# Values' products by head pair and key tile pair, and an earlier static order, in the attention stages of an eight-core block stack

## Chip, cores and metric

One Trainium2 chip, eight cores, each running the same program. A batch of the input belongs to each pair of cores, and each core of a pair computes it whole. There is no communication between cores. The metric is the device time in microseconds of the slowest core for one execution.

## The reference

The input x has 4 batches of 512 tokens with 128 features. Six blocks follow each other, each with a residual connection (some halved):

```
x = x + 0.5 * ffn0(layernorm(x))       # a causal attention (latent keys, values) and a mixture of 8 experts
x = x + attn0(layernorm(x))            # plain attention, not causal
x = x + 0.5 * ffn0(layernorm(x))       # the first block again, same weights
x = x + 0.5 * ffn1(x)                  # routed attention, top tokens per expert
x = x + attn1(layernorm(x))            # four layers of additive attention
x = x + 0.5 * ffn1(x)
```

The change touches the attentions of the first three. Each has 16 heads of 8 features over 512 tokens:

```
scores = einsum('bqhd,bkhd->bhqk', q, k) / sqrt(8)     # causal: above the diagonal -1e9
a = softmax(scores)
out = einsum('bhqk,bkhd->bqhd', a, v).reshape(B, S, D) @ Wo
```

## The kernel before

`attention` (from L350 on) is called three times: "mla1" (causal), "att" (not causal), "mla2" (causal). The experts' stage stands behind mla1 and mla2; the rest of the program follows. A stage begins when all engines have left the one before (`enter`, `leave`).

Inside a stage the 512 tokens are 4 tiles of 128, and the 16 heads are 8 pairs (p) or 4 quads (g). Queries and keys are kept as sums of three bfloat16 parts, side by side in slots of 64, so that one product of bfloat16 gives a score of float32 quality. The steps of a pair are these:

- `turn_max` (TensorE, L889): transposes of its queries and keys; ScalarE copies them out (`turn_max_out`, L710, L721).
- `max` (TensorE L917; VectorE L810 causal with the mask, L813 else): scores with queries on partitions, 8 a pair, for the row maxima alone. They go through three banks, S1.
- `max_rows` (GpSimd, L626 to L632): the maxima in three parts, into the queries' slots.
- `turn_q` (TensorE L889, VectorE L819): the queries turned again, with the maxima in them.
- `score` (TensorE L941, ScalarE L732): scores with keys on partitions, less the maximum, and the exponential into `probs` in float32. A causal pair has 6 rounds: key tile 0 of either head (512 columns), key tiles 1 and 3 of either (384 + 128), key tile 2 of either (256). A non-causal pair has 8 rounds of 512. Scores and, in a causal stage, turned queries go through three banks, S2, so that a score waits for the exponential of three places before.
- `select` (GpSimd L643, causal alone): zeroes above the diagonal in the probabilities of a round.
- `av` (TensorE, L958): the values' products, by quad and key tile. `v_ones` holds for each head 16 zeros, 8 values, a one and more zeros, 48 columns; a window of 32 columns of it is the stationary operand, probs the moving one, both float32 (two records of the profile for a product). Four heads use the four strips of 32 columns of the array. The window's place puts an even quad in rows 0 to 8 of each 32 and an odd quad in rows 16 to 24 of the same bank, AV. Of the last quad (g = 3, `FINAL`) the queries' first half goes to AV and the second half to another bank, `LAST_AV`.

At a stage's end ScalarE copies the first half of AV (L741) and the second half (L742), VectorE adds `LAST_AV` to the second (L839), and then, by halves: TensorE transposes (L982), VectorE divides by the sums (L825, L828), TensorE transposes back (L988), ScalarE copies (L745), TensorE projects (L995), and VectorE adds into the residual (L847). In a causal stage the residual is y, which GpSimd makes behind its last select: a power (L662), then four tiles (L665); L847 waits for all four (`base_made`). In mla1 GpSimd scales a weight ahead of that (L660).

The order of the work is static. Each step gets a due time in units of an eighth of a pair (the list `timed`, L485 to L512); all steps are sorted by it, and each engine runs its own share of the list in that order, waiting on semaphores. Constants set the due times: `score` how far a pair's scores come behind its maxima, `turn_ahead` how early the next pair is turned, `out_behind` and `out_step` ScalarE's copies of it, `av`, `av_step` the values' products, `last_av` those of the last quad, `av_out` and `turn_o` the copy and the turn of the first two quads (g = 1).

With these constants the end of TensorE's order is, in a causal stage: max(7,3,1), av(2,0), score(6,0), (6,1), (6,2), av(2,1), score(6,3), turn_q(7), av(2,3), score(6,4), (6,5), (7,0), av(2,2), score(7,1), (7,2), (7,3), (7,4), av(3,0), score(7,5), av(3,1), av(3,3), av(3,2). In the non-causal stage: turn_q(7), score(6,6), (6,7), (7,0) to (7,4), av(3,0), score(7,5), (7,6), av(3,1), score(7,7), av(3,2), av(3,3).

`setup` fills constants before mla1, among them `v_ones` (L251, L253, GpSimd). `make_masks` (L274 to L279) runs on GpSimd in mla1.

Of the kernel before, what the change touches and what calls it, by code (L numbers as in the profile page):

```python
# [17 lines left out]
P = 128  # L18
# [122 lines left out]
def open_buffers(nc, ctx, k):  # L141
# [11 lines left out]
    k.centre = sb("centre", [P, P])  # L153
    k.w_qkv_in = sb("w_qkv_in", [P, 3 * D])
# [55 lines left out]
def open_attention(nc, ctx, k):  # L210

    def sb(name, shape, dt=F32):
        return ctx.enter_context(nc.sbuf_tensor(f"attn_{name}", shape, dt))

    k.q_parts = sb("q_parts", [P, NT, H, SLOT], BF16)
    k.k_parts = sb("k_parts", [P, NT, H, SLOT], BF16)
    k.v_ones = sb("v_ones", [P, NT, H, 48])
    k.kT = sb("kT", [P, KEY_BUFS, 2, N], BF16)


def setup(nc, k, a):

    w = k.raw
    with ExitStack() as ctx:
        take = Semaphores(nc, ctx, k)
        consts = take("consts_made")
        with Part(k) as block:
# [17 lines left out]
            def _(pool):  # L245
# [7 lines left out]
                pool.memset(k.v_ones[:, :, :, 16 + HD:17 + HD], 1.0).then_inc(k.ones_made, 1)  # L253
# [16 lines left out]

def make_masks(pool, k):
# [7 lines left out]
    pool.memset(k.q_parts[:, :, :, 51:SLOT], 0.0).then_inc(k.masks_ok, 1)  # L279

# [69 lines left out]
def attention(nc, k, name, causal, fold=None, a=None):  # L350
# [10 lines left out]
    with ExitStack() as ctx:  # L361
# [62 lines left out]
        PAIRS = H // 2  # L424

# [51 lines left out]
        if causal:  # L477
            first_score, score, turn_ahead, out_behind, out_step, turn_q = 12.8, 16.3, 12.6, 1.4, 1.2, 12.4
            max_behind, q_out = 0, 1.0
            av, last_av, av_step, av_out, turn_o = 4.5, 2.9, 1.5, 3.6, 6.9  # L480
        else:
            first_score, score, turn_ahead, out_behind, out_step, turn_q = 12.7, 13.8, 9.0, 0.2, 0.5, 11.3
            max_behind, q_out = 0.1, 0.4
            av, last_av, av_step, av_out, turn_o = 2.6, 2.1, 0.9, 3.2, 6.0
# [15 lines left out]
        for g in range(QUADS):  # L500
# [3 lines left out]
            final = g == QUADS - 1  # L504
            if final:
                timed += [(e + last_av, ("av", g, kt)) for e, kt in zip(ends, key_order)]
            else:
                timed += [(e + av + av_step * i, ("av", g, kt)) for i, (e, kt) in enumerate(zip(ends, key_order))]
            if g == 1:
                done = ends[-1] + 3 * av_step  # L510
                timed += [(done + av_out, ("av_out", g)), (done + turn_o, ("o", g)), (done + turn_o + 1, ("o_out", g))]
        steps = [s for _, s in sorted(timed, key=lambda e: e[0])]  # L512
# [81 lines left out]
        with Part(k) as block:  # L594
# [80 lines left out]
            def _(act):  # L675
# [20 lines left out]
                def values():  # L696
# [3 lines left out]
                    for t in range(NT):  # L700
                        act.mul(v_ones[:, t, :, 16:16 + HD], V[:, P * t:P * t + P].rearrange("p (h e) -> p h e", e=HD),
# [152 lines left out]
            def _(pe):  # L854
# [90 lines left out]
                def av_step(b, g, kt):  # L945
# [7 lines left out]
                    if first and g == FINAL:  # L953
                        pe.wait_ge(max_read.sem, max_read(b, 8 * PAIRS))

                    def product(to, lo, hi, start, stop):
                        for j in range(4):
                            ins = pe.matmul(to[32 * j:32 * j + 32, lo:hi],  # L958
                                            v_ones[:, kt, 4 * g + j, 16 * (1 - g % 2):16 * (1 - g % 2) + 32],
                                            probs[:, g % 2, j, at[kt] + lo - q_from(kt):at[kt] + hi - q_from(kt)],  # L960
                                            start=start, stop=stop)
                        return ins

                    if g < FINAL:
                        ins = product(AV, q_from(kt), N, first and g % 2 == 0, last and g % 2 == 1)
                        if last:
                            ins.then_inc(av_ps.sem, 1)
                        return
                    if q_from(kt) < N // 2:
                        whole = kt == (1 if causal else key_order[-1])  # L970
                        ins = product(AV, q_from(kt), N // 2, False, whole)
                        if whole:
                            ins.then_inc(half_ps[0], 1)
                    ins = product(LAST_AV, max(q_from(kt), N // 2), N, first, last)
                    if last:
                        ins.then_inc(half_ps[1], 1)

                def half_turned(i):
                    pe.wait_ge(half_sb[i], 1)
                    for t in range(2):  # L980
                        u = 2 * i + t
                        ins = pe.transpose(end_bank(i)[:, P * t:P * t + P], oT[:, 1, P * u:P * u + P], k.ident[:, :])  # L982
# [1710 lines left out]
```

## Time and profile before

| what | us |
|---|---|
| median of 2 runs | 439.48 (429.98 and 448.98) |
| the profiled execution | 429.56 |
| its span, slowest core | 427.8 (cores 427.2 to 427.8) |
| TensorE busy | 392.7 (92%) |
| VectorE busy | 284.0 (66%) |
| ScalarE busy | 224.9 (53%) |
| GpSimd busy | 176.8 (41%) |

Times of rows are microseconds from the span's start. An engine's busy time holds the latencies of pipelined matmuls. The two causal stages stand at 5 to 62 and at 164.7 to 218.8, the non-causal one at 96 to 164.7.

### The profile page before, as it was taken

Reading aid. Unit: us, or ns where it says so; the run is one execution under the profiler, and the core shown is the slowest. Engines: PE = TensorE matmul, PEld = TensorE weight load, DVE = VectorE, ACT = ScalarE, POOL = GpSimd, SP = SyncE. Lnnn points to the kernel's source line nnn. Section 1 sums busy time; section 2 is a strip of 40 time slices with the busy share of each in tenths; the row PEclk is TensorE's granted clock in tenths of the full one; section 3 lists DMA queues with packets and bytes.
Section 4 is the critical chain, followed back from the end, with each engine's and each line's share of the span. In section 5 each row is a group of like instructions: output and inputs, shape, how many; then the busy total and the mean of one; then the engine's idle time right before and its main releaser. Section 6 shows DMA issues by size and latency. Waiting matters only on the chain.

```text
span 427.8 us, 8956 instructions; the slowest of 8 cores (427.2 to 427.8 us)
## 1 busy us (share of the span) xinstructions
PE 392.7 (92%) x2984; PEld 247.5 (58%) x3022; DVE 284.0 (66%) x1073; ACT 224.9 (53%) x504; POOL 176.8 (41%) x434
## 2 busy tenths in 40 slices
PE   8789989998899998799999999988999999998896
PEld 4544455775333336444466768577788888673365
DVE  7888634348988916888343378774848484838973
ACT  2799744346799774798725344322463636260121
POOL 6786672706611022876650016102635353537000
PEclk9999999999999999999999999999999999999999
DMA  1770000000000000000007630000000000000000
GB/s 45 222 229 4 2 2 1 0 2 1 2 1 2 2 0 2 0 3 2 2 3 216 174 104 1 2 2 2 0 2 2 0 2 0 2 1 2 0 3 25
DMA packets 14174, 11.40 MB, mean 27 GB/s; under 512 B 1512, under 2 KB 13104, under 8 KB 14128
## 3 DMA queue, kind: packets, MB, share of 16 engines
q1 hardware_dynamic: 13440, 10.50, 8.5%
q8 instruction: 24, 0.39, 0.4%
q10 hardware_dynamic: 688, 0.33, 0.3%
q14 instruction: 22, 0.18, 0.1%
HBM read 10.56 MB, written 0.26 MB: 25 GB/s over the span
## 4 chain that ended last, share of the span: by engine, by line
PE 61%; DVE 16%; ACT 10%; POOL 7%; issue 4%; PEldq 1%; DVEq 0%; POOLq 0%; ACTq 0%; PEld 0%
PE bank L958 7%; PE bank L1335 6%; PE bank L133 5%; PE bank L1320 5%; PE bank L941 5%; DVE att_rowmax L813 3%; PE bank L2592 3%; PE bank L2628 3%; PE bank L917 3%; ACT mla_probs L732 3%; PE bank L2552 2%; PE bank L1811 2%; PE bank L889 2%; PE bank L1746 1%; DVE mosa_work L1593 1%
## 5 line engine op out<-in xcount | busy, mean ns | idle before, releaser
L810 DVE CUSTOM_DVE_ANT_0 masked<-bank,mask_wide 128x512 bf16<-128x512 f32 (+3 forms) x128 | 56.1, 487 | 8.4 <-PE bank L917 7.1
L133 PE MATMUL bank<-blank 128*128 128x512 bf16 x206 | 56.1, 380 | 6.0 <-DVE mosa_work L1593 3.3
L732 ACT ACTIVATE mla_probs<-bank 128x512 f32<-128x512 f32 (+1 forms) x96 | 46.0, 530 | 10.5 <-PE bank L941 9.7
L813 DVE TENSOR_REDUCE att_rowmax<-bank 128x1 f32<-128x512 f32 x64 | 40.0, 682 | 3.7 <-PE bank L917 3.0
L732 ACT ACTIVATE att_probs<-bank 128x512 f32<-128x512 f32 x64 | 34.0, 603 | 8.1 <-PE bank L941 7.9
L643 POOL TENSOR_SCALAR_AFFINE_SELECT mla_probs<-mla_probs 128x128 f32<-128x128 f32 (+1 forms) x96 | 30.7, 333 | 15.4 <-ACT mla_probs L732 14.7
L917 PE MATMUL bank<-attn_kT,mla_qT_max 128*128 128x384 bf16 (+3 forms) x122 | 33.2, 297 | 3.8 <-DVE mla_rowmax L810 2.3
L1335 PEld LDWEIGHTS bank<-expert_w,moe_hidden 128*128 128x128 f32 x256 | 30.6, 192 | 7.8 <-issue 5.7
L133 PEld LDWEIGHTS bank<-blank 128*128 128x128 bf16 x226 | 20.5, 101 | 23.1 <-DVE mosa_work L1593 7.3
L1210 ACT ACTIVATE moe_hidden<-bank 128x512 f32<-128x512 f32 x32 | 17.2, 597 | 30.0 <-PE bank L1320 29.9
L1267 DVE SCALAR_TENSOR_TENSOR y<-bank,moe_gates,y 128x128 f32<-128x128 f32 x48 | 13.5, 343 | 29.0 <-PE bank L1335 29.0
L941 PE MATMUL bank<-mla_qT,attn_kT 128*128 128x384 bf16 (+3 forms) x123 | 29.3, 299 | 2.6 <-ACT mla_probs L732 1.5
L1335 PE MATMUL bank<-expert_w,moe_hidden 128*128 128x128 f32 x256 | 31.0, 276 | 0.4 <-ACT moe_hidden L1210 0.4
L1320 PE MATMUL bank<-moe_hT,expert_w 128*128 128x512 f32 x64 | 29.9, 595 | 0.0
L721 ACT COPY attn_kT<-bank 64x512 bf16<-64x512 bf16 x42 | 24.5, 583 | 0.4
L941 PE MATMUL bank<-att_qT,attn_kT 128*128 128x512 bf16 x62 | 23.2, 382 | 1.0 <-DVE att_qT L819 0.2
L958 PE MATMUL bank<-mla_probs,attn_v_ones 128*32 128x256 f32 (+3 forms) x288 | 23.1, 413 | 0.7 <-POOL mla_probs L643 0.3
L917 PE MATMUL bank<-attn_kT,att_qT_max 128*128 128x512 bf16 x59 | 21.7, 380 | 1.5 <-DVE att_rowmax L813 1.3
L889 PE MATMUL bank<-identb,attn_q_parts 128*128 128x128 bf16 x192 | 18.7, 220 | 3.7 <-DVE attn_q_parts L571 1.3
L941 PEld LDWEIGHTS bank<-mla_qT,attn_kT 128*128 128x128 bf16 x128 | 11.8, 97 | 17.6 <-ACT mla_probs L732 8.7
L917 PEld LDWEIGHTS bank<-attn_kT,mla_qT_max 128*128 128x128 bf16 x128 | 12.1, 97 | 16.4 <-DVE mla_rowmax L810 6.7
L889 PEld LDWEIGHTS bank<-identb,attn_q_parts 128*128 128x128 bf16 x192 | 12.8, 97 | 15.2 <-issue 4.0
(435 smaller groups left out, 867.3 us busy)
## 6 DMA issues: line engine op xcount, KB each, us to landing
mosa_w_qkv<-in_L_ffn_Wqkv SPq DMA_DIRECT2D x1, 1536.0 KB
expert_w<-in_L_ffn_w SPq DMA_DIRECT2D x1, 1024.0 KB, 5.5
add_wp<-in_L_attn_Wp SPq DMA_DIRECT2D x4, 256.0 KB, 6.3
add_w<-in_L_attn_W SPq DMA_DIRECT2D x4, 256.0 KB, 7.0
add_w<-in_L_attn_W SPq DMA_DIRECT2D x1, 1024.0 KB, 12.2
mosa_w_out<-in_L_ffn_Wo SPq DMA_DIRECT2D x1, 512.0 KB
add_wqk<-in_L_attn_Wq SPq DMA_DIRECT2D x1, 512.0 KB, 5.4
add_wqk<-in_L_attn_Wk SPq DMA_DIRECT2D x1, 512.0 KB, 5.8
```

The lines of the kernel that those rows point to most:

```text
L133: pe.matmul(bank[:, :], k.blank[:, 0:P], k.blank[:, :], start=True, stop=True)
L643: pool.affine_select(out=own, in_=own, compare_op=ALU.is_ge, fill=0.0, base=0, pattern=[[0, len(kts)], [1, P]], channel_multiplier=-1).the ...
L721: ins = act.copy(kT[own, p % KEY_BUFS, i - 1, :], TK[own, :])
L732: act.activation(probs[:, g % 2, 2 * (p % 2) + j, at[kt]:at[kt] + w], s2_bank("score", p, r)[:, 0:w], ACT.Exp).then_inc(probs_sb.sem, 1)
L810: dve.tensor_tensor_reduce(k.masked[:, n % 4, 0:keys(t)], S1[n % 3][:, 0:keys(t)], k.mask_wide[:, N - keys(t):N], 1.0, NEG, ALU.add, ALU.m ...
L813: dve.tensor_reduce(row, S1[n % 3][:, 0:keys(t)], AX.X, ALU.max).then_inc(max_read.sem, 1)
L889: ins = pe.transpose(dst[:, P * t:P * t + P], parts[:, t, 2 * p:2 * p + 2, :].rearrange("p h s -> p (h s)"), k.identb[:, :])
L917: ins = pe.matmul(S1[n % 3][:, 0:keys(t)], qT_max[:, p % QUERY_BUFS, P * t:P * t + P], kT[:, p % KEY_BUFS, j, 0:keys(t)], start=True, stop ...
L941: ins = pe.matmul(out[:, col:col + w], kT[:, p % KEY_BUFS, j, P * kt:P * kt + P], qT[:, buf, p % 2, q_from(kt):N], start=True, stop=True)
L958: ins = pe.matmul(to[32 * j:32 * j + 32, lo:hi], v_ones[:, kt, 4 * g + j, 16 * (1 - g % 2):16 * (1 - g % 2) + 32], probs[:, g % 2, j, at[k ...
L1320: ins = pe.matmul(hid_bank(e, c)[:, :], w1[:, e, P * c:P * c + P], hT[:, :], start=True, stop=True)
L1335: ins = pe.matmul(dst, hidden[:, e % 2, c, P * t:P * t + P], w2[:, e, c, :], start=c == 0, stop=c == CH - 1)
```

## The change

The last quad's values' products are split by head pair (pairs 6 and 7). A step `pair_av` takes two heads and two key tiles at once, one in each of the array's four strips: strips 0 and 1 the two heads with the first key tile, strips 2 and 3 with the second. The key tiles go by `KEY_PAIRS`: (0, 1) and (3, 2) in a causal stage, (0, 1) and (2, 3) else. The rows of each 32 now hold quad 2 at 0 to 8, pair 6 at 10 to 18 and pair 7 at 20 to 28, so `v_ones` has 52 columns with the values at 20. Only pair 7 has its second half in `LAST_AV`. The two key tiles' parts are added in the turn at the end: instead of a transpose against the identity, TensorE multiplies by a new constant matrix, `pair_sums`, made by four GpSimd instructions behind the masks. The constants of the order change: all those of the causal stages but `first_score`, `max_behind` and `q_out`, and `last_av` of the non-causal one.

The end of TensorE's order becomes, in a causal stage: score(5,4), av(2,0), max(7,3,1), score(5,5), (6,0), (6,1), av(2,1), score(6,2), av(2,3), score(6,3), turn_q(7), score(6,4), av(2,2), score(6,5), (7,0), pair_av(6,0), score(7,1), (7,2), (7,3), pair_av(6,1), score(7,4), (7,5), pair_av(7,0), pair_av(7,1). In the non-causal stage: turn_q(7), score(6,6), pair_av(6,0), score(6,7), (7,0) to (7,3), pair_av(6,1), score(7,4) to (7,7), pair_av(7,0), pair_av(7,1). In the middle of a causal stage, as for pair 4: before score(2,1), max(4,1,0), score(2,2), max(4,1,1), turn_max(6), av(0,1), max(4,2,0); after max(4,1,0), score(2,1), turn_max(6), av(0,1), max(4,1,1), score(2,2), av(0,3), max(4,2,0).

```diff
-    k.v_ones = sb("v_ones", [P, NT, H, 48])
+    k.v_ones = sb("v_ones", [P, NT, H, 52])
...
+def make_pair_sums(pool, k):
+    sums, rows = (m[:, :].rearrange("p (j c) -> p j c", c=32) for m in (k.pair_sums, k.ident))
+    pool.memset(k.pair_sums[:, :], 0.0).then_inc(k.pairs_blank, 1)
+    pool.wait_ge(k.pairs_blank, 1)
+    pool.tensor_copy(sums[:, :, 0:HD + 1], rows[:, :, 0:HD + 1]).then_inc(k.pairs_ok, 1)
+    for i in range(2):
+        own = slice(10 * i + 10, 10 * i + 11 + HD)
+        pool.tensor_tensor(sums[:, 2 * i:2 * i + 2, 16:17 + HD], rows[:, 0:2, own], rows[:, 2:4, own],
+                           ALU.add).then_inc(k.pairs_ok, 1)
...
+        KEY_PAIRS = (key_order[0:2], key_order[2:4])
...
         if causal:
-            first_score, score, turn_ahead, out_behind, out_step, turn_q = 12.8, 16.3, 12.6, 1.4, 1.2, 12.4
+            first_score, score, turn_ahead, out_behind, out_step, turn_q = 12.8, 16.8, 13.8, 1.0, 0.8, 12.9
             max_behind, q_out = 0, 1.0
-            av, last_av, av_step, av_out, turn_o = 4.5, 2.9, 1.5, 3.6, 6.9
+            av, last_av, av_step, av_out, turn_o = 3.5, 1.6, 1.0, 3.2, 6.8
         else:
             first_score, score, turn_ahead, out_behind, out_step, turn_q = 12.7, 13.8, 9.0, 0.2, 0.5, 11.3
             max_behind, q_out = 0.1, 0.4
-            av, last_av, av_step, av_out, turn_o = 2.6, 2.1, 0.9, 3.2, 6.0
+            av, last_av, av_step, av_out, turn_o = 2.6, 3.6, 0.9, 3.2, 6.0
...
-            final = g == QUADS - 1
-            if final:
-                timed += [(e + last_av, ("av", g, kt)) for e, kt in zip(ends, key_order)]
-            else:
+            if g < FINAL:
                 timed += [(e + av + av_step * i, ("av", g, kt)) for i, (e, kt) in enumerate(zip(ends, key_order))]
...
+        for p in (PAIRS - 2, PAIRS - 1):
+            for n, kts in enumerate(KEY_PAIRS):
+                end = 8 * p + score + max(8 * (r + 1) / R for r in range(R) if (1, kts[0]) in [c[:2] for c in rounds[r]]
+                                          or (1, kts[1]) in [c[:2] for c in rounds[r]])
+                timed.append((end + (last_av if p == PAIRS - 1 else av + av_step * n), ("pair_av", p, n)))
...
+                def pair_av_step(b, p, n):
+                    kts, final = KEY_PAIRS[n], p == PAIRS - 1
+                    done = max(r for r in range(R) for c in rounds[r] if c[1] in kts)
+                    ready = causal_sb if causal else probs_sb
+                    pe.wait_ge(ready.sem, ready(b, R * p + done + 1))
+                    w = 20 if final else 10
+
+                    def product(to, lo, hi, start, stop):
+                        ins = None
+                        for m, kt in enumerate(kts):
+                            own = max(lo, q_from(kt))
+                            if own >= hi:
+                                continue
+                            for j in range(2):
+                                rows = slice(64 * m + 32 * j, 64 * m + 32 * j + 32)
+                                ins = pe.matmul(to[rows, own:hi], v_ones[:, kt, 2 * p + j, 20 - w:52 - w],
+                                                probs[:, 1, 2 * (p % 2) + j, at[kt] + own - q_from(kt):at[kt] + hi - q_from(kt)],
+                                                start=start, stop=stop)
+                        return ins
+
+                    if not final:
+                        product(AV, 0, N, False, False)
+                        return
+                    whole = n == (0 if causal else 1)
+                    ins = product(AV, 0, N // 2, False, whole)
+                    if whole:
+                        ins.then_inc(half_ps[0], 1)
+                    if n == 0:
                         pe.wait_ge(max_read.sem, max_read(b, 8 * PAIRS))
+                    ins = product(LAST_AV, N // 2, N, n == 0, n == 1)
+                    if n == 1:
                         ins.then_inc(half_ps[1], 1)
 
                 def half_turned(i):
                     pe.wait_ge(half_sb[i], 1)
+                    pe.wait_ge(k.pairs_ok, 3)
                     for t in range(2):
                         u = 2 * i + t
-                        ins = pe.transpose(end_bank(i)[:, P * t:P * t + P], oT[:, 1, P * u:P * u + P], k.ident[:, :])
+                        ins = pe.matmul(end_bank(i)[:, P * t:P * t + P], oT[:, 1, P * u:P * u + P], k.pair_sums[:, :],
+                                        start=True, stop=True)
                     ins.then_inc(turned_o.sem, 1)
```

## Rows read from the trace of the kernel before

**Rows 1.** Spans and granted clock of the cores: the slowest core.
```profile
core 4: 427.8 us, clock 1.000
```
**Rows 2.** Windows by attention stage: window, length, then busy us (x instructions) by engine.
```profile
5.00:62.00 57.00, 50.55 (x431) 27.34 (x439) 40.29 (x177) 40.54 (x90) 39.89 (x119) 1.00 0.29 87
96.00:164.70 68.70, 63.46 (x438) 27.05 (x447) 51.14 (x109) 51.66 (x106) 20.32 (x65) 1.00 0.01 1
164.70:218.80 54.10, 48.90 (x426) 26.12 (x431) 38.53 (x171) 40.05 (x89) 37.54 (x114) 1.00 0.01 1
```
**Rows 3.** Timeline, end of the second causal stage: start, us, engine line op, [idle <-releaser].
```profile
213.45 0.29 POOL L643 TENSOR_SCALAR_AFFINE_SELECT mla_probs<-mla_probs 128x128 f32<-128x128 f32 x1 [0.49 <-ACT mla_probs L732]
213.72 1.01 POOL L662 TENSOR_TENSOR mla_scale<-mla_var,mla_half 128x4 f32<-128x4 f32 x1
214.84 3.15 POOL L665 TENSOR_SCALAR y<-x,mla_mv,mla_scale 128x128 f32<-128x128 f32 x4
...
216.61 1.17 PE L995 MATMUL bank<-w_mla_out,mla_oTn 128*128 128x128 f32 x8
...
218.02 0.76 DVE L847 TENSOR_TENSOR y<-bank,y 128x256 f32<-128x256 f32 x2 [1.90 <-POOL y L665]
```
**Rows 4.** Chain that ended last, end of the non-causal stage: start, us, engine, line.
```profile
158.60 1.48 PE bank L958 x24
...
160.10 0.37 ACT att_oT L741
...
160.96 0.44 DVE att_oT L839
...
161.44 0.44 PE bank L982 x2
...
162.31 0.22 PE bank L988 x2
...
162.99 0.72 PE bank L995 x4
```
**Rows 5.** Timeline, last scores and exponentials of the non-causal stage.
```profile
157.10 1.08 ACT L732 ACTIVATE att_probs<-bank 128x512 f32<-128x512 f32 x2 [0.34 <-PE bank L941]
...
158.22 0.39 PE L941 MATMUL bank<-att_qT,attn_kT 128*128 128x512 bf16 x1
...
158.64 0.60 ACT L732 ACTIVATE att_probs<-bank 128x512 f32<-128x512 f32 x1 [0.45 <-PE bank L941]
```
**Rows 6.** Chain that ended last, second causal stage: values' products of 512, 256, mixed columns.
```profile
196.62 0.99 PE bank L958 x8
...
202.22 0.57 PE bank L958 x8
...
212.97 1.52 PE bank L958 x32
```
**Rows 7.** Timeline, last scores, selects and exponentials of the second causal stage.
```profile
209.23 0.41 POOL L643 TENSOR_SCALAR_AFFINE_SELECT mla_probs<-mla_probs 128x256 f32<-128x256 f32 x1 [0.16 <-ACT mla_probs L732]
...
210.67 1.85 ACT L732 ACTIVATE mla_probs<-bank 128x512 f32<-128x512 f32 x4 [0.16 <-PE bank L941]
...
211.68 1.07 PE L958 MATMUL bank<-mla_probs,attn_v_ones 128*32 128x256 f32 x16
...
213.00 0.38 ACT L732 ACTIVATE mla_probs<-bank 128x256 f32<-128x256 f32 x1 [0.48 <-PE bank L941]
```
**Rows 8.** Timeline, set-up and the first causal stage's begin: GpSimd and VectorE.
```profile
1.96 2.66 POOL L251 MEMSET attn_v_ones<- 128x3072 f32 x1
...
5.04 0.48 DVE L759 BATCH_NORM_STATS2 mla_stats<-x 128x6 f32<-128x128 f32 x2 [0.35 <-PEq L116]
...
13.19 2.39 POOL L651 TENSOR_TENSOR mla_rest<-mla_rest,mla_hi 128x512 f32<-128x512 f32 x2 [2.03 <-DVE attn_q_parts L571]
```
**Rows 9.** A window of the second causal stage (columns as rows 2); waits ahead of L917.
```profile
187.00:197.00 10.00, 9.53 (x94) 4.78 (x97) 8.67 (x40) 9.00 (x21) 6.04 (x22) 1.00 0.01 2
...
  DVE mla_rowmax L810: 9.1, 24
```

More of the change, by code:

```diff
@@ L153, in open_buffers @@
     k.centre = sb("centre", [P, P])
+    k.pair_sums = sb("pair_sums", [P, P])
+    k.pairs_blank, k.pairs_ok = (ctx.enter_context(nc.semaphore(n)) for n in ("pair_sums_blank", "pair_sums_made"))
     k.w_qkv_in = sb("w_qkv_in", [P, 3 * D])
@@ L252, in _ @@
                 pool.wait_ge(k.ones_made, 1)
-                pool.memset(k.v_ones[:, :, :, 16 + HD:17 + HD], 1.0).then_inc(k.ones_made, 1)
+                pool.memset(k.v_ones[:, :, :, 20 + HD:21 + HD], 1.0).then_inc(k.ones_made, 1)
                 leave(pool, k)
@@ L279, in make_masks @@
     pool.memset(k.q_parts[:, :, :, 51:SLOT], 0.0).then_inc(k.masks_ok, 1)
+    make_pair_sums(pool, k)
 MASKS_OK = 3
@@ L700, in values @@
                     for t in range(NT):
-                        act.mul(v_ones[:, t, :, 16:16 + HD], V[:, P * t:P * t + P].rearrange("p (h e) -> p h e", e=HD),
+                        act.mul(v_ones[:, t, :, 20:20 + HD], V[:, P * t:P * t + P].rearrange("p (h e) -> p h e", e=HD),
                                 scale[:, 1, t:t + 1]).then_inc(v_sb.sem, 1)
@@ L952, in av_step @@
                         pe.wait_ge(o_sb.sem, 1)
-                    if first and g == FINAL:
-                        pe.wait_ge(max_read.sem, max_read(b, 8 * PAIRS))
[L956 to L973, printed above, removed]
@@ L974, in av_step @@
-                    ins = product(LAST_AV, max(q_from(kt), N // 2), N, first, last)
-                    if last:
+                    w = 16 * (g % 2)
+                    for j in range(4):
+                        ins = pe.matmul(AV[32 * j:32 * j + 32, q_from(kt):N], v_ones[:, kt, 4 * g + j, 20 - w:52 - w],
+                                        probs[:, g % 2, j, at[kt]:at[kt] + N - q_from(kt)],
+                                        start=first and g % 2 == 0, stop=last and g % 2 == 1)
@@ new lines, in av_step @@
+                    if last:
+                        ins.then_inc(av_ps.sem, 1)
+                def pair_av_step(b, p, n):
[24 more added lines that the diff above has]
+                    if n == 0:
+                        pe.wait_ge(max_read.sem, max_read(b, 8 * PAIRS))
+                    ins = product(LAST_AV, N // 2, N, n == 0, n == 1)
+                    if n == 1:
@@ L1025, in _ @@
                 PE_DOES.update({"x_turned": x_turned_step, "qkv": qkv_step, "turn_max": turn_max_step, "max": max_step,
-                                "turn_q": turn_q_step, "score": score_step, "av": av_step, "o": o_step,
+                                "turn_q": turn_q_step, "score": score_step, "av": av_step, "pair_av": pair_av_step, "o": o_step,
                                 "end": end})
```

## The prediction

> **What bounds the kernel now.** I read the cores first: core 4, the slowest, spans 427.8 us at a granted clock of 1.000, which is the upper level of 2.4 GHz, so nothing of the clock enters the sum [rows 1]. The execution's own time is 429.56 us, 1.76 us around the span. Then the windows by stage: the three attention stages take 57.0, 68.7 and 54.1 us, and TensorE is busy for 89, 92 and 90% of them [rows 2]; what lies between and behind them holds nothing that the change touches. So all that matters is which engine ends last in each attention stage, and that I read from the timeline and the chain of waits.
>
> In the causal stages it is not TensorE. In the second one (the first has the same form) the last select of the softmax ends at 213.74. GpSimd then does the power (1.01) and the four y tiles (3.15), to 217.99, and VectorE's additions into y start at 218.02: they had sat idle for 1.90 us with GpSimd as their releaser. TensorE's last products into the projection are over at 216.61 + 1.17 = 217.78 [rows 3]. The second addition needs that product and lasts 0.38, and it now starts at 218.40, so **TensorE's path has 0.6 us to spare**. A causal stage ends 5.04 us behind its last select, whatever the values' products do, as long as they stay inside those 0.6 us.
>
> In the non-causal stage GpSimd has nothing late. The chain runs through the exponentials, the last values' products (24 records, 1.48 us), ScalarE's copies, VectorE's addition, two transposes, two more and the projection [rows 4], with VectorE's last additions behind them.
>
> **The change part by part.**
>
> *Width of a values' product.* A step of four products on four strips of the array takes in the chain 0.99 us for 512 columns and 0.57 for 256: about 0.15 plus 0.21 for each 128 columns [rows 6]. I take the same for two heads by two key tiles: the widest of the four sets the time. Non-causal: four steps of 1.0 before, four of 1.0 after. Causal: before 1.07 and 1.52 [rows 6, 7]; after 0.99 (key tiles 0 and 1 of pair 6), 0.57 (3 and 2), 1.0 (pair 7, in two halves) and 0.57, so 3.1 against 2.6. TensorE has 0.5 us more to do in each causal stage, but two of the four steps can now go ahead of pair 7's scores.
>
> *The causal end.* Before, the scores of pair 7 run thus: ScalarE waits 0.16 ahead of the four exponentials at 210.67 and 0.48 ahead of the last, at 213.00, because score (7,5) stands behind the 1.07 us group at 211.68 [rows 7]. After, two things change places. Score (7,1) stands behind product (6,0) of 0.99, which must wait for select (6,3): that one ended at 209.23 + 0.41 = 209.64, so the product is over at 210.63 [rows 6, 7]. From a score's start to its exponential it is 0.42 (158.22 to 158.64 [rows 5]), so this exponential starts near 211.1, 0.4 late. Score (7,5) stands behind nothing but (7,4), whose group is the short one of 0.57, so the wait of 0.48 goes. Net -0.1, and I take **0 for each causal stage**. Its bounds: the 0.48 alone (-0.5), or the 0.4 with the 0.57 step exposed (+1.0). Behind the select nothing is shorter.
>
> *The turn with the pair sums.* Two transposes become two float32 products with 128 columns. The chain has 0.44 for the two transposes of L982 and 0.72 for four records, which are two such products, of L995 [rows 4]: +0.28 for a half, +0.56 for both. In the causal stages it lies inside the 0.6 us to spare; without that cover it would cost 0.56. In the non-causal stage the first half lies beside VectorE's addition of 0.44 at 160.96, and the second half is on the path: +0.28.
>
> The Trainium skill's page TensorE: Matmul & The Clock Gate, section Terms, has transposes in `transpose_mode` "4× faster for FP32", which speaks against this edit. The rows give a factor of two in the engine's records (two per product against one) and 0.28 us a half; by the page's factor, an estimate, one half would cost some 0.7, and a causal stage's slack would be used up. What this makes of the time is among the rivals.
>
> *The non-causal end.* Before, the last exponential is released by the score at 158.22, which stood behind a 1.0 us group [rows 5], and when it is done the group of 24 records still has most of its 1.48 us to run: ScalarE's copy starts at 160.10 [rows 4]. After: product (6,0) stands between scores (6,6) and (6,7) and starves ScalarE there by about 0.7 us (only one score is ahead of it); product (6,1) stands ahead of (7,4) and costs about 0.1; then (7,4) to (7,7) go without a product between them, and ScalarE's two waits of before, 0.34 and 0.45 [rows 5], are gone. The last exponential starts where it did, near 158.6, and takes 0.60 and a little for the signal until its product can start: 159.25. Behind it stands one step only, in two halves of 0.49 (1.48 over three), with the copied half first: 159.8 instead of 160.10, so -0.3. With +0.28 from the turn that is -0.02: **0 for the stage**. Bounds: -0.8, if the starving does not come, and +0.7, if all of it stays.
>
> *Set-up.* The table of values grows from 48 to 52 columns: the memset of 3072 elements takes 2.66, so 3328 take 2.88, +0.22. It ends at 4.62 with another small memset behind it, and the next part begins at 5.04 with VectorE's statistics [rows 8], so GpSimd becomes the last one there: **+0.2** (bounds 0 and 0.22). The pair-sum matrix costs four small GpSimd instructions behind the masks, priced by their nearest rows: 0.2 to 0.3 each, 1.0 together. They end before GpSimd's next work, which starts at 13.19 after 2.03 us of idle time [rows 8]: 0; without this cover 1.0. No queue of transfers is passed.
>
> *The causal order.* Scores come half an eighth of a pair later against the row maxima (16.8 for 16.3), the turns of the next pair are issued 1.2 such units earlier, the values' steps earlier by 1 to 3. On TensorE this moves, in pairs 3 to 7, one maximum product ahead of a score instead of behind it, and puts a turn or a values' step between the two maxima of a tile. No instruction is added. In the middle stretch (187 to 197) TensorE is busy for 9.53 of 10 us, ScalarE for 9.00, VectorE for 8.67 [rows 9]: TensorE's total is fixed, and a stall can hardly be taken out there, while VectorE's and ScalarE's 10% of air hides small ones. Value: 0; bounds -0.5 and +2.0 a stage (the upper one is a rival, below).
>
> **Sum.** 429.56 + 0.2 (set-up) + 0 (non-causal end) + 2 x 0 (causal ends) + 2 x 0 (causal order) = 429.76, or 429.8 us. The median of the two runs shown is 439.48, from 429.98 and 448.98; my number stands by the profiled execution and the lower of these.
>
> **The rivals.**
>
> *A, the forecast: moved work, hidden on one side and paid on the other.* 429.8, own range 428.5 to 431.0.
>
> *B, the order starves VectorE: slower.* The place is the pairs 3 to 7 of both causal stages, where a turn (0.4) and a values' step (0.78) now stand between maximum (p,1,0) and (p,1,1) instead of behind both. VectorE then has one masked reduction of 0.56 ahead of it where it had two, so it runs dry by about 0.5 us a time. It decides from the point where VectorE's rate sets the pair. For it: TensorE's maxima already wait for VectorE 24 times, 9.1 us in all [rows 9]. Against: VectorE is not full. If half of the ten times show, +2.5: 432.3.
>
> *C, the air at the ends goes: faster.* All of ScalarE's waits at the three ends vanish (0.16 + 0.48 in each causal stage [rows 7], 0.34 + 0.45 in the non-causal one [rows 5]), and nothing new comes: 429.8 - 2 x 0.64 - 0.8 = 427.7. For it: two steps of four no longer stand at the end. Against: product (6,0) is long, and only three score banks are ahead of ScalarE.
>
> *D, the turn is dearer than the rows say.* If a float32 product of 128 columns took 0.44, four times a transpose's 0.11 (0.22 for two, L988 in rows 4), each half would cost 0.66: the non-causal stage +0.4, a causal stage +1.3 less the 0.6 to spare, +0.7 each: 431.6. The Trainium skill's page TensorE: Matmul & The Clock Gate says so much by its factor. L995's rows bear the smaller price.
>
> *E, the change doesn't do what it says: the four products do not run at once.* If products of two key tiles ran one after another, a 512-column step would take 0.15 + 4 x 0.84 = 3.5 instead of 1.0: four steps in the non-causal stage +10, some 6 in each causal one, so 452. Against: the four of before differ in weights and in moving data just as much.
>
> **How the numbers follow.** A 0.48, B 0.27, C 0.19, D 0.03, E 0.03. Added up, the unknown costs reach from -2.8 (-0.8 at the non-causal end, -0.5 twice at the causal ends, -0.5 twice for the order) to +6.7 (0.7, 2 x 1.0, 2 x 2.0), which would need every one of them at its end. With B and C inside, each with its own spread, and no more than 2 in 10 outside, the range is 427.0 to 434.2. A measurement of this kernel can tell about 2% (8.6 us) from no change: faster by more 0.01, within 0.96, slower by more 0.03, which is E.
>
> **What would show it.** Right: GpSimd's L665 still the releaser of the additions in both causal stages, with about 0.2 to 0.6 us left to TensorE; the last select at the same distance from the stage's start; eight records where the turn had four; ScalarE's copy in the non-causal stage 0.3 us earlier against its last exponential; the first statistics 0.2 later. Wrong: the causal stages longer by over 0.5 us with VectorE idle for TensorE's L917 (B); ScalarE without waits ahead of pair 7's exponentials (C); a values' step of 512 columns that is longer than 1.1 us (E).

## The result, and the profile after

Some executions of either kernel run in a slower state, with cores at a lower granted clock, and are left out of the comparison. The changed kernel has a median of 431.14 us against 429.84 us of the kernel before on the same chip; the ratio is 1.0034, with a 95% interval from 1.0022 to 1.0045. That is 1.3 us slower by the medians and 1.5 by the ratio: within 2%, inside the stated range, and yet clear of no change, on the side on which I had put only a smaller chance. The profiled execution took 431.24 us, with this span on its slowest core (rows 1 had 427.8):

```profile
core 2: 429.5 us, clock 1.000
```

The end of the second causal stage, timeline, to be read beside [rows 3]:

```profile
215.29 1.01 POOL L681 TENSOR_TENSOR mla_scale<-mla_var,mla_half 128x4 f32<-128x4 f32 x1
...
216.41 3.16 POOL L684 TENSOR_SCALAR y<-x,mla_mv,mla_scale 128x128 f32<-128x128 f32 x4
...
218.61 1.18 PE L1032 MATMUL bank<-w_mla_out,mla_oTn 128*128 128x128 f32 x8
...
219.60 0.76 DVE L866 TENSOR_TENSOR y<-bank,y 128x256 f32<-128x256 f32 x2 [1.48 <-POOL y L684]
```

GpSimd still releases VectorE's additions, as before. But TensorE's projection now ends at 219.79, 0.2 us behind the first addition's start, where it ended 0.24 us ahead of it. Up to the second addition, which alone needs the late half, 0.2 us are left of the 0.6: most of the slack that the turn was to hide in has been used, and it sufficed.

The end of the non-causal stage, the chain that ended last, beside [rows 4]:

```profile
158.22 2.07 ACT att_probs L751 x4
160.30 0.04 issue
160.34 0.68 PE bank L995 x8
...
161.05 0.37 ACT att_oT L760
...
161.90 0.44 DVE att_oT L858
...
162.38 0.71 PE bank L1018 x4
...
164.21 0.72 PE bank L1032 x4
```

The chain goes through ScalarE's exponentials right up to the last product (before it went through a backlog of 24 records on TensorE), and the second turn has 0.71 where it had 0.44.

To place the loss I took instants from the timelines of all eight cores, formed the difference of two instants on each core, and took the median over the cores. These medians repeat within some 0.02 us from run to run in all stretches but one. That one is the way in mla1 from the first statistics to VectorE's first cast of the keys (L790, L809 after the change): single cores have 5.37 to 5.85 there before and 5.37 to 6.14 after, and E3, which has the set-up of before, has 5.38 to 6.16. In us:

| stretch | before | after | difference |
|---|---|---|---|
| start of mla1 | 5.04 | 5.21 | +0.17 |
| mla1, first statistics to that cast (uncertain) | 5.48 | 5.61 | +0.13 |
| mla1, that cast to the first exponential | 10.96 | 11.02 | +0.06 |
| mla1, first exponential to last | 34.58 | 34.83 | +0.25 |
| mla1, first exponential to the stage's end | 40.61 | 40.91 | +0.30 |
| att, first exponential to last | 47.96 | 48.22 | +0.26 |
| att, last exponential to ScalarE's copy of AV | 0.87 | 0.76 | -0.11 |
| att, that copy to the stage's end | 4.52 | 4.80 | +0.28 |
| att, whole | 68.08 | 68.51 | +0.43 |
| mla2, first exponential to last | 34.59 | 34.83 | +0.24 |
| mla2, whole | 53.95 | 54.26 | +0.31 |

0.17 + 0.06 + 0.30 + 0.43 + 0.31 = 1.27 us. The median of the cores' spans rose by 1.35 (427.59 to 428.94). The uncertain 0.13 is not shown to be the change's, since the stretch varies as much between kernels with the same set-up. In the causal stages 0.05 more is lost behind the last exponential: the last select comes 0.41 us behind its end, where it came 0.36 behind it.

ScalarE's timeline shows what the exponentials lost. The second causal stage after the change, the part that [rows 7] show of before; the number in brackets is idle time ahead of the group:

```profile
209.45 1.55 ACT L751 ACTIVATE mla_probs<-bank 128x512 f32<-128x512 f32 x3 [0.18 <-PE bank L960]
211.25 0.87 ACT L751 ACTIVATE mla_probs<-bank 128x256 f32<-128x256 f32 x2 [0.24 <-PE bank L960]
212.77 2.13 ACT L751 ACTIVATE mla_probs<-bank 128x512 f32<-128x512 f32 x5 [0.65 <-PE bank L960]
```

The same stretch before, with the two groups ahead of those in [rows 7]:

```profile
207.03 2.14 ACT L732 ACTIVATE mla_probs<-bank 128x512 f32<-128x512 f32 x4 [1.16 <-PE bank L941]
209.36 1.15 ACT L732 ACTIVATE mla_probs<-bank 128x256 f32<-128x256 f32 x3 [0.20 <-PE bank L941]
```

Before, ScalarE waits 0.20 + 0.16 + 0.48 = 0.84 us; after, 0.18 + 0.24 + 0.65 = 1.07. The difference, 0.23, is the stretch's 0.24. The wait of 0.48 ahead of the last score has gone, as forecast; 0.65 ahead of (7,1) came, and 0.24 ahead of (6,5), where the new order puts av(2,2) between two short scores. The non-causal stage after, beside [rows 5]:

```profile
155.34 2.55 ACT L751 ACTIVATE att_probs<-bank 128x512 f32<-128x512 f32 x5 [0.72 <-PE bank L960]
158.22 2.06 ACT L751 ACTIVATE att_probs<-bank 128x512 f32<-128x512 f32 x4 [0.33 <-PE bank L960]
```

0.72 + 0.33 where there was 0.34 + 0.45: +0.26, the whole of that stretch.

### The profile page after: what moved, and what is told of

It is laid out like the page before. It is cut to its first block, busy times and chain, and to the rows that moved or that the text cites. A ratio compares the mean times of both kernels' runs of the same rounds, so it can differ in the third digit from the quotient of the medians.

```text
span 429.5 us, 8920 instructions; the slowest of 8 cores (428.7 to 429.5 us)
## 1 busy us (share of the span) xinstructions
PE 394.4 (92%) x2964; PEld 248.8 (58%) x3002; DVE 285.4 (66%) x1073; ACT 225.4 (52%) x504; POOL 177.5 (41%) x438
## 4 chain that ended last, share of the span: by engine, by line
PE 63%; DVE 17%; POOL 7%; ACT 7%; issue 5%; DVEq 0%; POOLq 0%; ACTq 0%
PE bank L1372 6%; PE bank L974 6%; PE bank L133 6%; PE bank L1357 5%; PE bank L960 5%; PE bank L936 4%; DVE att_rowmax L832 3%; PE bank L2629 3%; PE bank L2665 3%; PE bank L2589 2%; PE bank L1848 2%; PE bank L995 2%; PE bank L908 2%; PE bank L1783 1%; DVE mosa_work L1630 1%
## 5 line engine op out<-in xcount | busy, mean ns | idle before, releaser
L662 POOL TENSOR_SCALAR_AFFINE_SELECT mla_probs<-mla_probs 128x128 f32<-128x128 f32 (+1 forms) x96 | 29.8, 333 | 10.7 <-ACT mla_probs L751 9.9
L936 PE MATMUL bank<-attn_kT,mla_qT_max 128*128 128x384 bf16 (+3 forms) x120 | 31.1, 297 | 3.2 <-DVE mla_rowmax L829 1.7
L960 PE MATMUL bank<-mla_qT,attn_kT 128*128 128x384 bf16 (+3 forms) x125 | 30.4, 299 | 1.6 <-ACT mla_probs L751 1.1
L974 PE MATMUL bank<-mla_probs,attn_v_ones 128*32 128x512 f32 (+3 forms) x192 | 17.9, 444 | 1.0 <-DVE mla_o L847 1.0
```

Source lines behind the costliest of these rows:

```text
L662: pool.affine_select(out=own, in_=own, compare_op=ALU.is_ge, fill=0.0, base=0, pattern=[[0, len(kts)], [1, P]], channel_multiplier=-1).the ...
L936: ins = pe.matmul(S1[n % 3][:, 0:keys(t)], qT_max[:, p % QUERY_BUFS, P * t:P * t + P], kT[:, p % KEY_BUFS, j, 0:keys(t)], start=True, stop ...
L960: ins = pe.matmul(out[:, col:col + w], kT[:, p % KEY_BUFS, j, P * kt:P * kt + P], qT[:, buf, p % 2, q_from(kt):N], start=True, stop=True)
L974: ins = pe.matmul(AV[32 * j:32 * j + 32, q_from(kt):N], v_ones[:, kt, 4 * g + j, 20 - w:52 - w], probs[:, g % 2, j, at[kt]:at[kt] + N - q_ ...
```

## The experiments

Two theories stood against each other for the causal stages. O: the new static order costs it. P: a values' step of 1.0 us starves ScalarE where too few scores are ahead of it. Q, a rival of P later: TensorE has too much work at the end wherever it stands. E1 to E4 ran on one chip, whose granted clock in the experts' stages was lower on most cores (0.92 to 0.97), E5 to E8 on another, E9 and E10 together; each ratio is against the kernel before on the same chip. The stretches of the attention stages can be compared over all of them, as medians over the cores (two cores of E1 had a clock of 0.81 early in mla1 and are off these medians).

**E1: the order alone.** The kernel before, with

```diff
-            first_score, score, turn_ahead, out_behind, out_step, turn_q = 12.8, 16.3, 12.6, 1.4, 1.2, 12.4
+            first_score, score, turn_ahead, out_behind, out_step, turn_q = 12.8, 16.8, 13.8, 1.0, 0.8, 12.9
...
-            av, last_av, av_step, av_out, turn_o = 4.5, 2.9, 1.5, 3.6, 6.9
+            av, last_av, av_step, av_out, turn_o = 3.5, 2.9, 1.0, 3.2, 6.8
```

> The kernel before with the causal stages' new constants alone (last_av kept at 2.9); the last quad's products stay by quad and key tile. The changed kernel lost about 0.3 us in each causal stage between its first exponential and its last select. Theory O (the order costs it): this kernel shows the same two losses, +0.6 us in all, ratio 1.0014, and the last select of the second causal stage comes late by 0.6. Theory P (the product of pair 6 starves ScalarE at the end, the order is neutral): no loss, ratio 1.000 within 0.0005.

Ratio 1.0008 (0.9995 to 1.0021). First exponential to last: 34.66 in both causal stages, +0.08 and +0.07; the stages end 0.08 and 0.09 later. ScalarE in the second causal stage:

```profile
209.60 1.55 ACT L732 ACTIVATE mla_probs<-bank 128x512 f32<-128x512 f32 x3 [0.18 <-PE bank L941]
211.40 2.62 ACT L732 ACTIVATE mla_probs<-bank 128x256 f32<-128x256 f32 x6 [0.25 <-PE bank L941]
214.49 0.38 ACT L732 ACTIVATE mla_probs<-bank 128x256 f32<-128x256 f32 x1 [0.48 <-PE bank L941]
```

The waits are 0.18 + 0.25 + 0.48 = 0.91 against 0.84. The order puts 0.25 ahead of (6,5), and in return there is none ahead of (7,1), where 0.16 stood before: its price is 0.08 us a stage. Most of O falls.

**E2: the pair products in the old order.** The changed kernel with E1's two lines turned round, the second with last_av 2.9 for 1.6.

> The changed kernel with the causal stages' old constants: the pair products stay, at places worked out from av 4.5, av_step 1.5, last_av 2.9, so that pair 6's first product comes behind score (7,1) instead of ahead of it. Theory O: the two causal losses of 0.3 us go, ratio to the kernel before 1.002 instead of 1.0034. Theory P: they stay, or most of them, ratio 1.003 to 1.0034.

Ratio 1.0032 (1.0017 to 1.0046). First exponential to last: 34.82 in both, +0.24 and +0.23. So the order gives nothing back. The pair products cost 0.23 in the old order, and in the new one 34.83 - 34.66 = 0.17 on top of the order's 0.08. ScalarE in the second causal stage:

```profile
212.63 1.15 ACT L751 ACTIVATE mla_probs<-bank 128x256 f32<-128x256 f32 x3 [0.20 <-PE bank L960]
213.94 0.60 ACT L751 ACTIVATE mla_probs<-bank 128x512 f32<-128x512 f32 x1 [0.15 <-PE bank L960]
215.25 1.64 ACT L751 ACTIVATE mla_probs<-bank 128x512 f32<-128x512 f32 x4 [0.71 <-PE bank L960]
```

Pair 6's first product stands one score later here, and makes ScalarE wait 0.71 one score later.

**E3: the turn alone.** The kernel before, with

```diff
-                        ins = pe.transpose(end_bank(i)[:, P * t:P * t + P], oT[:, 1, P * u:P * u + P], k.ident[:, :])
+                        ins = pe.matmul(end_bank(i)[:, P * t:P * t + P], oT[:, 1, P * u:P * u + P], k.ident[:, :],
+                                        start=True, stop=True)
```

> The kernel before with its last turn (two halves of two transposes) as float32 products against the identity. By my working the non-causal stage loses 0.28 us (its second half alone is on the path), the causal stages nothing (0.56 us inside 0.6 us to spare): ratio 1.0006. Rival: the slack of the causal stages is smaller than read, or the halves both count: +0.3 to +0.6 in each stage as well, ratio 1.002 to 1.003.

Ratio 1.0005 (0.999 to 1.0019). Non-causal stage +0.28, all of it behind ScalarE's copy of AV, as worked out. Causal stages 0.01 and 0.00, with TensorE's slack smaller by 0.27 in each: half of the 0.56 that the working had for both halves.

**E4: the constants alone.** The kernel before with 52 columns and the pair-sum matrix made by the change's own function.

```diff
-    k.v_ones = sb("v_ones", [P, NT, H, 48])
+    k.v_ones = sb("v_ones", [P, NT, H, 52])
...
     pool.memset(k.q_parts[:, :, :, 51:SLOT], 0.0).then_inc(k.masks_ok, 1)
+    make_pair_sums(pool, k)
```

> The kernel before with 52 columns for the values' table (values still at 16) and with the pair-sum matrix made and not read. By my working +0.2 us at the first stage's beginning, from the memset, and nothing for the four GpSimd instructions: ratio 1.0005, the first statistics at 5.2 instead of 5.0. Rival: the four instructions are on the path of the first keys' rest as well: +1.2, ratio 1.003, with L651 (or its line here) about 1 us later.

Ratio 1.0006 (0.999 to 1.0022). First statistics at 5.21, +0.17; from there to the first exponential 16.82 us, against 16.77 in E3 on the same chip, whose constants are the old ones. From VectorE's first cast to the first exponential it is 11.00 against 10.95: the four instructions cost 0.05, for a reason that the last section shows.

**E5 and E6: the steps moved, non-causal.** The changed kernel, with places for pair 6's products set by hand (E5 has only the first entry):

```diff
+        behind = {} if causal else {(6, 0): (7, 1), (6, 1): (7, 4)}
         for p in (PAIRS - 2, PAIRS - 1):
...
+                if (p, n) in behind:
+                    q, r = behind[p, n]
+                    timed.append((8 * q + score + r * 8 / R + 0.01, ("pair_av", p, n)))
+                    continue
```

> The changed kernel with one step moved in the non-causal stage: pair 6's first product comes behind score (7,1) instead of behind (6,6), so that three scores are ahead of ScalarE when it runs. In the changed kernel ScalarE waits 0.72 us there and 0.33 ahead of (7,4), and from first to last exponential the stage takes 48.22 us against 47.96 before. Theory P (a product at a place with too few scores ahead starves ScalarE): the 0.72 goes, 48.22 becomes 47.6, unless it comes back ahead of (7,4). Theory Q (TensorE has too much work there wherever it stands): 48.1 to 48.2 stays.

E5: first exponential to last 47.95 instead of 48.22, so -0.27, not the -0.6 that P named; a wait came back elsewhere. The stage takes 68.24. It was executed only twice, and no ratio is given.

> As e5, and pair 6's second product behind score (7,4) instead of (7,3). Theory P: both waits go, first to last exponential 47.96 - 0.34 - 0.45 = 47.2 to 47.4, the non-causal stage about 0.9 us shorter than in the changed kernel; ratio to the kernel before 1.0012 to 1.0015. Theory Q: no change against the changed kernel, 1.0034.

E6: 47.68, so -0.54 against the changed kernel and -0.28 against before; the stage takes 67.98, 0.53 shorter than in the changed kernel, where 0.9 was expected. P's direction, with little more than half of its size, and Q fails. Ratio 1.0018 (1.0 to 1.0035). ScalarE, then the two steps on TensorE:

```profile
153.95 2.07 ACT L756 ACTIVATE att_probs<-bank 128x512 f32<-128x512 f32 x4 [0.40 <-PE bank L965]
156.35 1.57 ACT L756 ACTIVATE att_probs<-bank 128x512 f32<-128x512 f32 x3 [0.33 <-PE bank L965]
158.10 1.57 ACT L756 ACTIVATE att_probs<-bank 128x512 f32<-128x512 f32 x3 [0.17 <-PE bank L965]
...
154.92 1.07 PE L1000 MATMUL bank<-att_probs,attn_v_ones 128*32 128x512 f32 x8
...
156.67 1.06 PE L1000 MATMUL bank<-att_probs,attn_v_ones 128*32 128x512 f32 x8
```

Even with all three banks filled first, a step of 1.0 us leaves 0.33 and 0.17. The steps start at 154.92 and 156.67; 1.0 for the step and 0.42 for the next score to reach ScalarE give 156.34 and 158.09. The exponentials that ScalarE has in hand at these starts last only until 156.02 and 157.92.

**E7: the steps moved, causal.** The changed kernel with the old causal constants and `behind = {(6, 0): (7, 3), (6, 1): (7, 5)} if causal else {}`.

> The changed kernel with the causal stages' old constants, and there pair 6's first product behind score (7,3) and its second behind (7,5); the non-causal stage as in the changed kernel. First to last exponential of a causal stage is 34.59 us before, 34.83 in the changed kernel. Theory P: 34.59 - 0.4 = 34.2, and the stages end 0.3 to 0.6 us earlier than in the changed kernel, ratio about 1.001. Theory Q: 34.8, ratio 1.003. Rival within P: the products now pile up behind the last exponential and TensorE's path ends the stage, so that the exponentials gain and the end doesn't.

Ratio 0.9994 (0.9978 to 1.001). First exponential to last 34.16 and 34.17: -0.67 against the changed kernel, -0.42 against before. E2 has the same constants and 34.82, so -0.65 is the moves' alone. Both stages end 0.7 us earlier than in the changed kernel, more than the 0.3 to 0.6 expected. ScalarE in the second:

```profile
207.25 2.14 ACT L756 ACTIVATE mla_probs<-bank 128x512 f32<-128x512 f32 x4 [1.16 <-PE bank L965]
209.59 1.15 ACT L756 ACTIVATE mla_probs<-bank 128x256 f32<-128x256 f32 x3 [0.20 <-PE bank L965]
210.90 2.30 ACT L756 ACTIVATE mla_probs<-bank 128x512 f32<-128x512 f32 x5 [0.15 <-PE bank L965]
```

The 0.48 of before and the 0.65 of the changed kernel are both gone, with the same products in the kernel. P is shown; Q fails.

**E8: all moves, and the table in two parts.** E6 and E7, and three key tiles of the table in the set-up, the fourth with the ones behind the masks:

```diff
-                pool.memset(k.v_ones[:, :, :, :], 0.0).then_inc(k.ones_made, 1)
+                pool.memset(k.v_ones[:, 0:3, :, :], 0.0).then_inc(k.ones_made, 1)
...
     pool.memset(k.q_parts[:, :, :, 51:SLOT], 0.0).then_inc(k.masks_ok, 1)
+    pool.memset(k.v_ones[:, 3:NT, :, :], 0.0).then_inc(k.ones_made, 1)
```

> The moves of e6 and e7 together, and the fourth key tile of the values' table (with the ones) set behind the masks instead of in the set-up. Against the kernel before: set-up 0 (the first statistics back at 5.04 or earlier), two causal stages -0.3 each, the non-causal stage -0.4 with the turn's +0.26 in it: about -1 us, ratio 0.9975. By theory Q: 1.003.

Ratio 1.0014 (0.9998 to 1.0029), so the expected 0.9975 was missed. The attention's later stretches are those of E6 and E7 (34.16, 47.68, 34.16), and the first statistics are back at 5.04. But from there to the first exponential mla1 takes 17.67 instead of 16.45: +1.22, more than the gain. The last section shows what it is made of: a cast held up by the moved memset on every core, and a lower granted clock on four.

**E9: all moves, the table whole.** As E8, with the whole table in the set-up and only the ones behind the masks.

> The moved pair products of e6 and e7 together, the causal stages' old constants, and of the values' table only the small memset of the ones set behind the masks; the table itself stays in the set-up. By theory P, from the stages as e6 and e7 measured them: causal stages -0.41 and -0.42, non-causal -0.11, set-up 0 in place of +0.17: -0.9 us against the kernel before, ratio 0.998. In e8 the first stage lost 1.2 us between its first statistics and its first exponential; if that came from the long memset of the fourth key tile beside VectorE's first keys, it is gone here (16.4 to 16.6 us); if it came from the moves themselves, it stays.

Ratio 0.9994 (0.9985 to 1.0003): not clear of the kernel before. The stages are as expected (-0.41, -0.12, -0.43), but the first statistics came at 5.09, and the stretch behind them took 17.09, with 16.5 to 18.0 on single cores, against 16.76 in E10 on the same chip. Six cores have 11.11 to 11.14 from VectorE's first cast to the first exponential (10.96 before), and two have 12.6: on these two the granted clock was at 0.50 from 19 to 22 us (last section). It is not in every execution: three of the eleven have no core with a mean clock below 0.999 and took 428.80, 429.21 and 429.22 us, 0.7 to 1.1 less than the 429.9 of before, as expected; the other eight, each with cores at 0.996, took 429.77 to 430.22.

**E10: no pair products at all.** The kernel before, with its last quad's steps behind the last score in the causal stages:

```diff
-                timed += [(e + last_av, ("av", g, kt)) for e, kt in zip(ends, key_order)]
+                timed += [(max(e + last_av, 8 * (PAIRS - 1) + score + 8 * (R - 1) / R + 0.01) if causal else e + last_av, ("av", g, kt))
+                          for e, kt in zip(ends, key_order)]
```

> The kernel before, its last quad in the causal stages still by quad and key tile, but all four of its steps behind the last score. Theory P: ScalarE's 0.48 us ahead of the last score goes here too, so first to last exponential is 34.59 - 0.45 = 34.15; but TensorE then has 2.6 us of products behind the last score instead of 1.5, of which 0.5 us more than before stand behind the last exponential, while its path has only 0.2 to 0.4 us to spare: the stage ends by TensorE, between -0.1 and +0.3 us against before. Rival: the stage still ends by GpSimd, -0.4 each, and the gain of e7 needs no pair products.

Ratio 0.998 (0.9971 to 0.999), the fastest kernel of this study and clear of the one before. First exponential to last 34.00 in both, -0.58, and the stages end 0.53 us earlier. My working of its end was wrong, and the rival named beside it held. The end of the second stage:

```profile
211.78 2.37 PE L959 MATMUL bank<-mla_probs,attn_v_ones 128*32 128x256 f32 x48
...
214.07 3.16 POOL L666 TENSOR_SCALAR y<-x,mla_mv,mla_scale 128x128 f32<-128x128 f32 x4
...
216.32 1.18 PE L996 MATMUL bank<-w_mla_out,mla_oTn 128*128 128x128 f32 x8
217.26 0.76 DVE L848 TENSOR_TENSOR y<-bank,y 128x256 f32<-128x256 f32 x2 [1.43 <-POOL y L666]
```

The 48 records run without a gap and end at 214.15; before, the 32 behind the last score ended at 214.49 [rows 6]. The first exponential of the stage is 0.24 earlier here on this core, so in the stage's own time the products end 0.1 earlier. They are not later, since the last exponential has come 0.58 earlier too. GpSimd still ends the stage, with 0.08 us to spare for TensorE (0.22 in mla1).

## Why the prediction was wrong

The time lay in the range, which was 7 us wide; the forecast was next to no change, and 1.3 to 1.5 us came. By its steps:

- **Causal ends, forecast 0 each, measured +0.30 and +0.31.** This is the step that failed. "Net -0.1" came from 0.4 for the first product and -0.48 for the last score. Counted from the stage's first exponential, (7,1) starts 0.86 later than before, and (7,5) makes up 0.63 of it: net +0.23. The loss was mis-sized. The working released the first product by select (6,3) at 209.64, the select's end in the old order. The trace of the changed kernel has

```profile
211.36 1.05 PE L995 MATMUL bank<-mla_probs,attn_v_ones 128*32 128x512 f32 x8
```

  on a core whose stage began 1.24 us later, so 210.12 by the times of before: 0.48 later than in the sum. One part is that exponential (6,3) itself comes 0.32 later in the new order (0.30 in E1). The order alone makes this good by (7,1), which is 0.07 late in E1 without any wait ahead of it; with the product in between there is the wait of 0.65. So order, product and last score give 0.07 + 0.65 - 0.48 = 0.24. E2 has the same loss in the old order, with a wait of 0.71, and E7 shows that it is the product's place and not its length. The bound of +1.0 held the loss; the value taken within the bounds was too low.
- **Non-causal end, forecast 0, measured +0.43.** Two terms were mis-sized. The second product was to cost 0.1, and ScalarE waited 0.33 ahead of (7,4). The gain behind the last exponential was to be 0.3, and was 0.11: the sum had 0.49 for the first half of the last step, which takes 0.68 in the chain. The 0.7 for the first product (0.72) and the 0.28 for the turn (0.28) held.
- **Causal order, forecast 0, measured +0.08 a stage (E1).** Held. Rival B, that it starves VectorE to the stage's cost, did not come, although TensorE now waits for VectorE's maxima more often in all:

```profile
  DVE mla_rowmax L829: 15.6, 38
```

  against 24 times and 9.1 us [rows 9]. In the middle of a stage single exponentials do come later, (5,5) by 1.2 us, but (6,0) is back in time: those waits cost nothing at the end of the stages.
- **Set-up, forecast +0.2, measured +0.17 (E4).** Held. The pair-sum matrix, forecast nothing, costs 0.05: not by its place on GpSimd, but by VectorE's cast beside its memset (last section).
- **The turn in the causal stages, hidden: held (E3).** The term of 0.56 for both halves was twice too large: E3 takes 0.27 of the slack, since the first half stands beside VectorE's addition, as it does in the non-causal stage. Rival D falls: E3 has 0.27 to 0.28 for two products. The Trainium skill's page TensorE: Matmul & The Clock Gate, section Terms, has a factor of four between float32 work with and without `transpose_mode`; this kernel's rows, 0.44 for two transposes and 0.71 for two products with the latency in both, do not show so much, and the measurement decides.
- **Rival E falls:** a step of two heads by two key tiles of 512 columns takes 1.00 us in the chain, as one of four heads did:

```profile
156.87 1.00 PE bank L995 x8
```

- **Rival C** needed the air at the ends to go and nothing to come, -0.64 in a causal stage. E7 and E10 came near it, with -0.42 and -0.58 between first and last exponential, at other places in the order.

## What to carry to other kernels

When long work is put into an in-order queue between short items that feed another engine, its price is set by its place: count what the fed engine still has in hand when it starts, add the latency of the next item, and do so for every long item, also those that are only shifted by one place. A wait at the end can often be had by moving the old work behind the last short item, without new products; try that before the work is split. E10 shows it for the causal stages; for the non-causal one it was not tried. And a stage that ends by an engine off the path (here GpSimd) gives every tenth that its last input comes earlier, and nothing for the rest.

## What the runs showed of the hardware

**GpSimd's memsets hold up VectorE.** In mla1 the first keys' cast (128x256, float32 to bfloat16) stands beside GpSimd's memsets. From the timelines of core 2, before and in E8:

```profile
10.10 0.79 POOL L279 MEMSET attn_q_parts<- 128x832 bf16 x1
...
10.63 0.41 DVE L790 CAST mla_first_hi<-mla_first_in 128x256 bf16<-128x256 f32 x1
```

```profile
10.90 1.13 DVE L815 CAST mla_first_hi<-mla_first_in 128x256 bf16<-128x256 f32 x1
...
11.09 0.79 POOL L293 MEMSET attn_v_ones<- 128x832 f32 x1
```

The cast ends 0.14 us behind the last of the memsets that follow each other without a gap: 11.03 against 10.89 before, 12.03 against 11.88 in E8. In the changed kernel the small memset of the pair sums is the last, at 11.66, and the cast ends at 11.80, after 0.55 us; in E9 it takes 0.67. In the two later stages no memset stands beside it, and the same cast takes 0.29. The Trainium skill's page SBUF — State Buffer, section SBUF: two separate sides, calls the port pair that GpSimd and some of VectorE's operations take an exclusive lock: whichever starts first has it for the whole instruction, and the other is blocked. The ends in these four traces agree with that. The same shows in the set-up, where the tensor_scalar beside the table's memset takes until that memset's end, 1.39 us in E4.

**The clock.** The cast is not all of E8's 1.22 us. From the cast's start to the first exponential it was 10.96 us before. Four cores of E8 have 11.62 or 11.63, the cast's 0.7; three have 13.1, and one 12.2. On these last four the granted clock was at 0.50 of 2.4 GHz, which is 1.2, for about 3 us. Windows of three cores, 19 to 22 us (length, then the busy time of PE, PEld, DVE, ACT and POOL with their counts, the clock, the mean busy share of the DMA engines and their GB/s): core 0 of E8, core 6 of E9, and core 2 of E9, which kept its clock.

```profile
19.00:22.00 3.00, 3.00 (x12) 1.15 (x10) 1.79 (x6) 1.64 (x3) 2.77 (x10) 0.50 0.57 150
```

```profile
19.00:22.00 3.00, 3.00 (x12) 1.40 (x11) 1.79 (x6) 1.43 (x3) 2.87 (x10) 0.50 0.62 157
...
19.00:22.00 3.00, 3.00 (x25) 1.51 (x24) 3.00 (x12) 1.82 (x4) 2.87 (x10) 1.00 0.63 160
```

TensorE has 12 records of matmuls in that time instead of 25, and the first exponential comes 1.5 us later on core 6 of E9 than on core 2 (17.98 and 16.49 from the first statistics), though both began the first turn at 13.03. The cores of E8 and E9 that are low in this window are those with the longest spans: 428.5 to 428.8 in E8 against 426.9 to 427.9, and 428.1 in E9 against 426.5 to 427.4. Core 6 of E8 was low earlier, from 14.5 to 18 us, and lost 0.6. All the other executions of E8 that the ratio counts have cores at 0.996 too.

Ahead of it TensorE had been idle before the first turn. On core 0 of E8 (the idle time is in the brackets):

```profile
13.48 0.40 PE L914 MATMUL bank<-identb,attn_q_parts 128*128 128x128 bf16 x4 [1.88 <-DVE attn_q_parts L596]
```

That idle time is 1.07 us in the kernel before, 1.24 in the changed one, 1.37 in E9 and 1.87 in E8, on every core. No core of the first two profiles was low, two of E9 and four of E8. But in E1, on another chip, two cores had 0.81 in mla1 behind 1.07 us of it. That the idle time is what the clock fell for was not tested.
